# Reciprocal norms of the queries moved from the queries into the softmax of a local attention

## The edit

The multiplication of the queries by their reciprocal norms is taken out; GpSimd's sum writes the queries' place in QKN directly. The scores then lack the factor of their row. The exponentials take it as their scale, one column of RN for a head, and a new multiplication of the row maxima by it gives the bias. RN has four buffers in place of one, as the factor is now read two slots later.

```diff
-        rn = sb("rnorm", [P, 16], ctx=ctx)
+        RN = [sb(f"rnorm{u}", [P, 16], ctx=ctx) for u in range(4)]
...
+        def query_norm(i, j):
+            h = 2 * (j % NG) + j // NG
+            return RN[i % 4][:, h:h + 1]
...
-                        pool.tensor_tensor(A1[:, Q_], A1[:, Q_], A2[:, Q_], ALU.add).then_inc(q["radd"].sem, 1)
+                        after(pool, q["tq"], i - 1)
+                        pool.tensor_tensor(QKN[:, Q_], A1[:, Q_], A2[:, Q_], ALU.add).then_inc(q["radd"].sem, 1)
...
-                        after(pool, q["qkn"], i - 1, 2)
-                        after(pool, q["qkn"], i - 1, 1)
-                        pool.tensor_tensor(rn[:, :], ss[:, :], mhalf[:, :], ALU.pow).then_inc(q["rn"].sem, 1)
+                        after(pool, q["ex"], i - 4, 2)
+                        pool.tensor_tensor(RN[i % 4][:, :], ss[:, :], mhalf[:, :], ALU.pow).then_inc(q["rn"].sem, 1)
...
-                        after(pe, q["qkn"], i, 2)
+                        after(pe, q["radd"], i, 2)
                         after(pe, q["ev"], i)
                         for p in range(NG):
                             last = pe.transpose(R[0][:, p * P:(p + 1) * P], QKN[:, p * P:(p + 1) * P], ident[:, :])
...
-                            last = act.activation(PP[:, j, :], SCH[:, j, :], ACT.Exp, bias=mx[:, j:j + 1])
+                            last = act.activation(PP[:, j, :], SCH[:, j, :], ACT.Exp, bias=mx[:, j:j + 1], scale=query_norm(i, j))
...
-                        dve.tensor_reduce(mx[:, :], SCH, AX, ALU.max, negate=True).then_inc(q["nmx"].sem, 1)
+                        dve.tensor_reduce(mr[:, :], SCH, AX, ALU.max, negate=True).then_inc(q["nmr"].sem, 1)
+                        after(dve, q["nmr"], i)
+                        after(dve, q["rn"], i)
+                        dve.tensor_tensor(mx[:, :].rearrange("p (a c) -> p c a", a=2), mr[:, :].rearrange("p (a c) -> p c a", a=2),
+                                          RN[i % 4][:, 0:HEADS].rearrange("p (c a) -> p c a", a=2), ALU.mult).then_inc(q["nmx"].sem, 1)
...
-                    if has(n, 1):
-                        i, b, t = tile(n - 1)
-                        after(dve, q["radd"], i, 2)
-                        after(dve, q["rn"], i)
-                        after(dve, q["tq"], i - 1)
-                        dve.tensor_tensor(heads(QKN, 0), heads(A1, 0), rn[:, 0:HEADS].unsqueeze(2).to_broadcast([P, HEADS, DH]),
-                                          ALU.mult).then_inc(q["qkn"].sem, 1)
```

More of the change, by code:

```diff
@@ L566, in attention_sems @@
 def attention_sems(steps):
-    names = ("w_in tab xst hps ht vps ssm rn tq tk eq ek ev sc nmx pv d3 ot eot wo xadd qkps sq ssq rot radd "
+    names = ("w_in tab xst hps ht vps ssm rn tq tk eq ek ev sc nmr nmx pv d3 ot eot wo xadd qkps sq ssq rot radd "
              "qkn ex pt ept").split()
-    two = "tab d3 qkps sq ssq rot radd qkn ex pt ept".split()
+    two = "tab d3 qkps sq ssq rot radd ex pt ept".split()
     made = {k: steps("att_" + k, 2 if k in two else 1) for k in names}
@@ L599, in local_attention @@
         VX = [sb(f"vx{t}", [P, HEADS, DH + 1], ctx=ctx) for t in range(TB)]
-        mx = sb("score_neg_max", [P, HEADS], ctx=ctx)
+        mr = sb("score_neg_max", [P, HEADS], ctx=ctx)
+        mx = sb("score_shift", [P, HEADS], ctx=ctx)
         PP = sb("probs", [P, HEADS, P], ctx=ctx)
@@ L814, in _ @@
                         pe.matmul(R[0][:, :], HT[:, t * P:(t + 1) * P], wq[:, 2 * INNER:], start=True, stop=True).then_inc(q["vps"].sem, 1)
-                        after(pe, q["qkn"], i, 1)
+                        after(pe, q["qkn"], i)
                         if has(n, 3):
@@ L965, in _ @@
                         after(dve, q["tk"], i - 1)
-                        dve.tensor_tensor(heads(QKN, 1), heads(A1, 1), rn[:, HEADS:2 * HEADS].unsqueeze(2).to_broadcast([P, HEADS, DH]),
+                        dve.tensor_tensor(heads(QKN, 1), heads(A1, 1), RN[i % 4][:, HEADS:2 * HEADS].unsqueeze(2).to_broadcast([P, HEADS, DH]),
                                           ALU.mult).then_inc(q["qkn"].sem, 1)
@@ L977, in _ @@
                         after(dve, q["sq"], i, 1)
-                        after(dve, q["qkn"], i - 1, 1)
+                        after(dve, q["qkn"], i - 1)
                         dve.tensor_tensor(heads(A1, 1), heads(QK, 1), table(t, 1), ALU.mult)
-                    if has(n, 1):
-                        i, b, t = tile(n - 1)
-                        after(dve, q["radd"], i, 2)
-                        after(dve, q["rn"], i)
-                        after(dve, q["tq"], i - 1)
-                        dve.tensor_tensor(heads(QKN, 0), heads(A1, 0), rn[:, 0:HEADS].unsqueeze(2).to_broadcast([P, HEADS, DH]),
-                                          ALU.mult).then_inc(q["qkn"].sem, 1)
                     if has(n, 0):
@@ L1001, in _ @@
                         after(dve, q["sq"], i, 2)
-                        after(dve, q["qkn"], i - 1, 2)
+                        after(dve, q["radd"], i - 1, 2)
                         dve.tensor_tensor(heads(A1, 0), heads(QK, 0), table(t, 0), ALU.mult)
```

## The program it belongs to

```python
q = l2norm(q) * qs
k = l2norm(k) * ksc
q, k = rotary_xpos(q, k)
...
bq = q.reshape(b, h, w, WINDOW, d) * QK_SCALE
...
sim = jnp.einsum('bhwid,bhwjd->bhwij', bq, bk)
...
attn = jax.nn.softmax(sim, axis=-1)
out = jnp.einsum('bhwij,bhwjd->bhwid', attn, bv)
```

## The kernel as it stood

| what | value |
|---|---|
| time, median of 3 (lowest, highest) | 481.43 us (477.43, 483.25) |
| span of the profiled execution, slowest core | 480.3 us |
| span of the other cores | 472.1 to 479.0 us |
| busy over the span: TensorE, VectorE, ScalarE, GpSimd | 69%, 62%, 48%, 42% |
| starts of VectorE's L952, first five of a layer | 36.68, 44.33, 51.96, 60.43, 68.55 us |
| VectorE's row maxima, L958, median | 1214 ns |
| VectorE's reciprocal of 8 columns, L1008, mean in the first layer | 196 ns |

### Profiler output for the unedited kernel

The page is one execution under the profiler, slowest core; times in us unless marked ns, Lnnn a source line. Parts: engine busy times, 40 slices in busy tenths (PEclk is TensorE's granted clock), DMA queues, the critical chain, the costliest instruction groups (busy, mean ns, idle before and its releaser), DMA issues.

```text
span 480.3 us, 7850 instructions; the slowest of 8 cores (472.1 to 480.3 us)
## 1 busy us (share of the span) xinstructions
PE 333.6 (69%) x2684; PEld 201.9 (42%) x2684; DVE 298.4 (62%) x783; ACT 228.8 (48%) x572; POOL 200.2 (42%) x252
## 2 busy tenths in 40 slices
PE   0537899970929589999439293363269999896992
PEld 0213577750625246776326152121145555363540
DVE  5547888938331688897463354265067775657877
ACT  2444878761512277877333335201156667824362
POOL 2338786707100568674161211201045446615354
PEclk9958999995867889999959587667579999998786
DMA  8331212110030211212000001644100000000001
GB/s 221 94 104 27 46 24 48 24 34 0 2 101 7 62 35 24 46 24 48 12 0 6 12 3 66 151 121 89 70 32 4 4 2 3 1 2 1 1 12 33
DMA packets 18525, 19.15 MB, mean 40 GB/s; under 512 B 8410, under 2 KB 14966, under 8 KB 17782
## 3 DMA queue, kind: packets, MB, share of 16 engines
q1 hardware_dynamic: 17958, 18.39, 15.2%
q10 hardware_dynamic: 528, 0.26, 0.2%
HBM read 11.57 MB, written 2.10 MB: 28 GB/s over the span
## 4 chain that ended last, share of the span: by engine, by line
PE 33%; DMA 12%; DVE 11%; POOL 5%; issue 2%; ACT 2%; SPq 2%; DVEq 0%; POOLq 0%; ACTq 0%
DMA q_stack<-neg_max_parts 5%; PE o_t_quad L1380 4%; DMA s_shifted<-S 4%; PE scores_a L1341 3%; PE scores_b L1368 3%; PE scores_b L1778 3%; DMA k_stack<-qk_split 3%; DVE maxima L1535 2%; DVE h_normed L138 2%; PE qk_ps L803 1%; POOL rnorm L685 1%; PE o_back L1790 1%; PE scores_a L1790 1%; PE o_ps L737 1%; PE scores_a L1343 1%
## 5 line engine op out<-in xcount | busy, mean ns | idle before, releaser
L1535 DVE TENSOR_REDUCE maxima<-scores_a 128x1 f32<-128x512 f32 (+3 forms) x128 | 53.3, 482 | 39.1 <-PE scores_a L1343 39.0
L1486 ACT ACTIVATE probs_t<-scores_b 128x512 f32<-128x512 f32 (+1 forms) x96 | 44.4, 523 | 43.8 <-PE scores_b L1368 43.0
L1341 PE MATMUL scores_a<-k_stack,q_stack 128*128 128x512 bf16 (+3 forms) x128 | 38.4, 335 | 17.5 <-DMA k_stack<-qk_split 15.0
L685 POOL TENSOR_TENSOR rnorm<-sumsq,mhalf 128x16 f32<-128x16 f32 x16 | 46.6, 2911 | 4.5 <-DVE sumsq L1000 3.7
L1368 PE MATMUL scores_b<-q_stack,k_stack 128*128 128x512 bf16 (+3 forms) x128 | 32.9, 316 | 17.2 <-DMA q_stack<-neg_max_parts 16.7
L1101 PE MATMUL qk_ps<-ident,h_normed 128*128 128x128 f32 x16 | 4.5, 435 | 45.4 <-DVE h_normed L138 26.9
L681 POOL TENSOR_TENSOR rot_a<-rot_a,rot_b 128x512 f32<-128x512 f32 x16 | 20.4, 1273 | 33.3 <-DVE rot_b L990 33.3
L1305 POOL TENSOR_SCALAR_AFFINE_SELECT probs_t<-probs_t 128x384 f32<-128x384 f32 x64 | 24.6, 410 | 15.9 <-ACT probs_t L1486 15.7
L1343 PE MATMUL scores_a<-mk 128*128 128x128 bf16 x128 | 30.1, 237 | 0.0
L1341 PEld LDWEIGHTS scores_a<-k_stack,q_stack 128*128 128x128 bf16 x128 | 13.1, 105 | 35.2 <-DVE maxima L1535 17.2
L677 POOL TENSOR_TENSOR rot_a<-rot_a,rot_b 128x512 f32<-128x512 f32 x16 | 25.7, 1605 | 0.0
(11 more groups left out here) (229 smaller groups left out, 982.0 us busy)
## 6 DMA issues: line engine op xcount, KB each, us to landing
vx<-v SPq DMA_DIRECT2D x32, 130.0 KB, 2.3
q_stack<-qk_split SPq DMA_DIRECT2D x12, 192.0 KB
k_stack<-qk_split SPq DMA_DIRECT2D x12, 192.0 KB
wq<-in_L_ffn_wqkv SPq DMA_DIRECT2D x2, 768.0 KB, 6.0
qk_split<-qk_parts SPq DMA_DIRECT2D x2, 768.0 KB, 7.8
w_routed<-in_L_ffn_Wr SPq DMA_DIRECT2D x1, 1024.0 KB, 8.1
w<-in_L_ffn_w SPq DMA_DIRECT2D x2, 341.0 KB
rot_const<-c_rot SPq DMA_DIRECT2D x1, 512.0 KB, 6.5
```

Source lines behind the costliest of these rows:

```text
L685: pool.tensor_tensor(rn[:, :], ss[:, :], mhalf[:, :], ALU.pow).then_inc(q["rn"].sem, 1)
L1341: pe.matmul(o, q[:, h, i * P:(i + 1) * P], k[:, h, 0:(i + 1) * P], start=True, stop=False, skip_group_check=True)
L1486: act.activation(PT[n % 3][c][:, lo:hi], B[:, lo:hi], ACT.Exp).then_inc(ex.sem, 1)
L1535: last = dve.tensor_reduce(MX[u % 2][:, m % MG, i:i + 1], A[:, OFF[i]:OFF[i] + (i + 1) * P], AX, ALU.max)
```

## A guess before measuring

TensorE was taken to bound full slots at 8.3 us, until slower exponentials make ScalarE's ring pass it; two layers of -2 + 2.5 + 0.5 gave +2 us, so 483 us, range 477.5 to 488.5.

## Measured

Slower: a run takes 1.2% more time than it did.

The changed kernel took 486.94 us (486.64 to 487.26), the kernel before 482.34 us (median of four, 477.43 to 484.05): a ratio of 1.0115, 95% interval 1.0067 to 1.0162. It became slower by 1.2%, 4.6 us by the medians, where about 2 us were forecast.

The account below looks back on a forecast made before the run.

Parts of the forecast that it names:

- TensorE, not VectorE, limits a full slot: Full attention pipe: TensorE busy for all 12.00 us of 12, VectorE for 10.78; a slot takes about 8.3 us.
- the exponentials cost 0.8 us a slot and push a ring of waits 0.5 us past the limit: ScalarE, full slots: eight exponentials 0.1 us slower each; their ring of about 8 us passes TensorE's 8.3 by some 0.5.
- this comes to 3 us a layer, drain included: Slower exponentials, each attention layer: 2.5 us over five full slots, plus half a microsecond in the drain.
- ScalarE's 1.4 us of idle time before the output copy is no slack: ScalarE before the output copy: its 1.43 us of idle time lies in a ring of about 8 us.
- the filling slots give back 2 us a layer: Three 7.63 us slots while the pipe fills: loop about 1 us shorter; 2 us a layer credited, as TensorE is nearly busy.
- the 1 us credited to a slot: Filling slots: loop shortened by VectorE's wait of 0.37 us and the removed pass of about 0.6 us.
- the new multiplication takes 0.2 us and needs no term in the sum: VectorE, each slot: multiplication of 8 columns, some 0.2 us by the reciprocal of that size; not in the sum.
- the sum of +2 us: Whole kernel: two layers of -2 for filling slots, +2.5 for full slots and +0.5 for the drain.
- the largest term: Slower exponentials in each attention layer: +2.5 us in full slots and +0.5 us in the drain.
- the two smaller ones: Filling slots' gain of 2 us a layer, and the new VectorE multiplication of some 0.2 us, given no term.

## Looking back

### Why the prediction was right, and where it was wrong

The main cause: the exponentials became slower, as they now read a scale per partition besides the bias. With both additions of the change left out the kernel took 480.39 us, with a scale column alone put back 485.12 us. One exponential of 128 columns went from 394 to about 480 ns, four in a row from 1.14 to 1.50 us.

- **That TensorE, not VectorE, limits a full slot: right.** With the pass over the queries taken out and nothing put in, full slots stayed at 8.31 us, and TensorE was still busy for 12.00 of 12 us. VectorE spent what it had saved waiting for the squares, 0.77 us in the slot read.
- **That the exponentials cost 0.8 us a slot and push a ring of waits 0.5 us past the limit: right in kind, sized too high.** The ring is ScalarE's output copy, its exponentials and query copy, TensorE's scores and transposes, and the next output copy. Two groups of four exponentials, each longer by 0.36 us, are 0.72 us a slot, and the ring passed the limit by 0.36 us: full slots went from 8.31 to 8.67 us, also when the scale column was the only edit of the kernel before (485.60 us against 482.91).
- **That this comes to 3 us a layer, drain included: right in the sum, by luck in part.** It measured 6.0 us in both layers, but four full slots and the slot behind them gave only 1.9 us of a layer's 3. The third slot lost 0.8 us, which no term had: the later row maxima let GpSimd's sum of the queries begin ahead of VectorE's norm of the keys, which then took 1.62 us in place of 0.70.
- **That ScalarE's 1.4 us of idle time before the output copy is no slack: right.** It stood at 1.42 us after the change, inside the ring, while the slot got longer.
- **That the filling slots give back 2 us a layer: wrong.** This term of the sum was mis-sized. The bare removal brought 1.7 us in both layers together, nearly all in the first. Three slots of 7.63 us were counted, but the kernel before has two; its third took 8.47 us. In those two VectorE's wait for GpSimd and the pass over the queries were the limit, but the next limit lay close: the sum of squares waited for TensorE's projection of the next queries and ScalarE's squares. In the first layer this took 0.4 us of the 1 us credited to a slot. In the second it took all: in the first slot the projection ran while TensorE's granted clock fell to 0.50 and took 1.64 us in place of 1.12, and in the second ScalarE loaded a table for 1.28 us.
- **That the new multiplication takes 0.2 us and needs no term in the sum: wrong.** It took 0.17 us where no sum of GpSimd had begun before it, but 0.86 us in the median. With it as the only addition the third slot of each layer took 9.05 us against 8.24 us, since VectorE came behind GpSimd's sum there; in the changed kernel exponentials waited 0.33 us for it in that slot. It cost 2.3 us in the two layers alone and 1.2 us on top of the scale, which had already caused that collision.

So the sum of +2 us came out as +4.6 us in time, 5.6 us in the traces of the attention: -1.7 for the removal, +6.0 for the scale, +1.2 for the multiplication on top of it (rounded). The time stayed in the range, 1.6 us below its upper end, because the largest term came out as charged, in part by luck; the two smaller ones both erred to the fast side.

The Trainium skill, "ScalarE: Activation LUTs", section "What ACT_TABLE_LOAD costs", has each pointer operand of an activation add about 93 ns. The traces agree: four exponentials grew by 0.36 us, 0.09 us each.

### What to carry to other kernels

A factor "for free" in an activation isn't free when it adds an operand per partition, here 0.09 us each: count such operands, times the instructions, and put the cost on the engine that receives it. Before an engine's idle time is taken for slack, see whether it lies inside a ring of waits that closes on the same engine. And when a wait is removed, look for the wait that stands just behind it, for that bounds the gain. Last, a delay of a few tenths of a microsecond can turn round the order in which two engines begin, and cost more than the delay itself: here 0.36 us made a slot 0.8 us longer.

### What was not expected of the hardware

An operation of VectorE on 8 columns took 0.17 us or up to 1.31 us. In the changed kernel's trace 96 of 128 took 0.74 us or more; each of them began when a sum of GpSimd, with two inputs in SBUF, had begun, and ended 0.03 to 0.04 us behind it. The other 32 took 0.17 to 0.29 us. GpSimd's power on 16 columns, 2.91 us long in the trace, had no such effect: 14 multiplications that began and ended during it took 0.17 us.

The order decides who pays: where VectorE's norm of the keys came first it took 0.70 us and GpSimd's sum 1.72 us, where the sum came first it took 1.27 us and the norm 1.75 us. The Trainium skill, "SBUF — State Buffer", section "Who interferes with whom", says it in one sentence: "Issue order, not op shape, decides who blocks." The traces agree with it on the sums and norms.
